# Gate and up weights of the experts: split in slices during the first layer and fetched ready from DRAM; first expert products in the last iteration

## The chip, the cores and the metric

The kernel runs on one core of one Trainium2 chip. The metric is the device time of one execution in microseconds; several runs are taken and the median is compared. The engines of the core are TensorE (PE), VectorE (DVE), ScalarE (ACT), GpSimd (POOL) and SyncE (SP, which here only issues DMAs).

## What is computed

An audio tower in three steps, all in float32. Tokens: 128 sequences of 46 patches of 512 values are embedded to 256 and normalised. Then two retention layers, then a mixture of 8 experts of which each token takes 2. The core of the reference:

```python
h = layernorm(patches @ W.T + b) * gamma + beta
for i in range(2):                                   # retention layers
    xn = layer_norm(x, ln1)
    heads = retention(xn, Wq[i], Wk[i], Wv[i])       # 8 heads of 32, decay mask, no softmax
    x = swish(xn @ Wg[i]) * group_norm(heads) @ Wo[i] + x
    x = gelu(layer_norm(x, ln2) @ ffn_w1[i]) @ ffn_w2[i] + x
xf = layernorm(h + x)                                # experts
probs = softmax(xf @ router_w.T); top-2 gates kept
for e in range(8):
    gate, up = split((xf * dense_gate[:, e]) @ gate_up_w[e].T)
    out += (silu(gate) * up) @ down_w[e].T
```

## The kernel before, in words

The 5888 tokens are cut into 16 blocks of 368 (8 sequences). The two layers are a software pipeline: iteration n (from -1 to 34, `ITERATIONS`) runs stages of different blocks side by side, by the table `STAGES`. "attend" works on block n, "mix" (output projection) on block n-1, "feed" (the 256-1024-256 network) on n-2, "finish" and "route" (final normalisation, router) on n-3, "place" and "scatter" (rows written to DRAM by expert) on n-4. Iterations 0 to 15 belong to the first layer and also embed the next block; 16 to 31 to the second. `ITEMS` is 32 and `LAST` is 34, so n = 32 to 34 have ever fewer stages. Each engine has its own program with this iteration as a Python function, so the order on every engine is written out by hand, and a PSUM bank of each product is fixed in `BANKS`; an engine waits on `filled` and `emptied` semaphores of the bank. The order of products on PE is `group_order`: q, k, embed, yT, xn2T, v, g, wo, ffn1(0), xfT, ffn1(1), logits, scores, ffn1(2), ffn1(3), y, ffn1(4..7), ffn2(0..1), xnT, ffn2(2), prefix. The third part of wo and ffn1(1) both have bank 2.

Products that need more than one pass are computed in halves: a weight or an activation is split into `hi` (rounded to fp32r, an ACT copy) and `lo` (the rest, a DVE or POOL subtraction), and three products hi*hi, lo*hi, hi*lo are added.

On DVE an iteration of the first layer runs in this order: the two `sine_product`s (L1331, they wait for the swapped q and k by DMA), then for "embed" the addition of the bias (`hb`, L1220), its statistics (L1167, L1171), L1369, and L1373, which ends with `h_ready`; then the two gates of "attend" (L1381), the statistics of `hb` again, `add("wo", ...)` which writes `x_mid` (L1220) and frees banks 1, 3, 2, the statistics of `x_mid`, `hid_lo(0)` and so on.

The experts: the rows of each expert are cut into tiles of 128; 99 tiles in all (`TILES`). `tab` holds each tile's expert and first row. It is made in two steps: `first_table` in n = 33 for the first `SAFE` tiles, whose rows are scattered early (`EARLY` blocks), and `tell_tiles(SAFE, ...)` when the last block is placed. A tile t with buffer u goes through SP `load_tile`, DVE `prepare_rows`, PE `turn_in`, ACT `front` (hi), DVE `rows_lo`, PE `gate_up` (L862), ACT `swish`, DVE `hidden` (L1583), PE `turn_hidden` (L869), DVE `hidden_turned`, PE `down` (L882), ACT `back`, POOL `add_tile` (adds the rows to the output in DRAM, L1766). These tiles start behind the iterations, in loops over pairs (`even`, `odd`).

The gate and up weights of an expert are 2048 columns of each partition (1 MB), the down weights 1024 (0.5 MB). Before, SP loads them raw in n = 33 and 34 (`load_expert`, L596 and L597; some issues come earlier on the time axis, as SP runs ahead), ACT copies the hi half (`split_experts`, L1084) and DVE subtracts (L1499); POOL passes on the arrival of the down weights behind all iterations. `w_e` lies over buffers of the layers, which is why the loads wait for these.

The last block's way: DVE adds and measures `hb`, POOL makes the root, ACT normalises (L1011), PE turns (xfT) and multiplies (logits), DVE subtracts the maximum (`shift_logits`), POOL takes the power (L1726), DVE chooses (`choose(0)` to `choose(11)`), PE counts (`prefix`), DVE places, POOL scatters.

Of the kernel before, what the change touches and what calls it, by code (L numbers as in the profile page):

```python
# [14 lines left out]
P = 128  # L15
# [15 lines left out]
EARLY = 14  # L31
# [20 lines left out]
DN = EC * D  # L52
RAW = 1024
# [84 lines left out]
def group_order():  # L138
# [17 lines left out]
    for c in range(DC):  # L156
        yield "route", ("xfT", c)
    yield "feed", ("ffn1", 1)
# [11 lines left out]
    for c in range(DC):  # L170
# [5 lines left out]
BANKS = {"q": (1, 3), "k": (0, 2), "embed": (4, 5, 6), "yT": (1, 3), "xn2T": (0, 2), "v": (4, 7), "g": (5, 6), "wo": (1, 3, 2), "xfT": (4, 7),  # L176
         "logits": (0,), "scores": (4, 5, 6, 7), "y": (0, 2), "ffn1": (0, 2, 1, 3, 4, 5, 6, 7), "ffn2": (1, 3, 6), "xnT": (4, 5), "prefix": (7,)}


def plan_ring():  # L180
# [4 lines left out]
    for n in ITERATIONS:  # L185
        for stage, key in group_order():
            if Iteration(n).has(stage) and (n, key[0]) != (LAST, "prefix"):
                plan[n, key] = (where[key], uses[where[key]])
                uses[where[key]] += 1
# [3 lines left out]
def build(nc, x_d, w_tok_d, w_att_d, w_f1_d, w_f2_d, w_rt_d, w_gu_d, w_dn_d, fm_d, tm_d, rope_d, decay_d, sq_d, small_d, out_d):  # L193
    rows_d = nc.dram_tensor("expert_rows", [SLOTS, ROW], F32).ap()
    h_d = nc.dram_tensor("embedded", [TOKENS, D], F32).ap()
    xr_d = nc.dram_tensor("between_layers", [TOKENS, D], F32).ap()

    with ExitStack() as ctx:
# [31 lines left out]
        resid_xf = sb("resid_xf", [P, 3 * D + 6 * ROW])  # L230
        resid = resid_xf[:, 0:3 * D].rearrange("p (j d) -> p j d", d=D)
        xf_both = resid_xf[:, 3 * D:].rearrange("p (k j d) -> p k j d", k=2, d=ROW)
# [63 lines left out]
        xfT = buf("xfT", [P, DC, 3 * P])  # L296
        hb = buf("hb", [P, 3, D])
# [22 lines left out]
        e_hid = two_later("e_hid", [P, EFF])  # L320
        e_hidT = two_later("e_hidT", [P, EC, P])
# [12 lines left out]
        past = sb("past", [P, SAFE * EXPERTS], where=later)  # L334
        tile_e = sb("tile_e", [P, SAFE], where=later)
        tile_c = sb("tile_c", [P, SAFE], where=later)
        tile_f = sb("tile_f", [P, 2, SAFE], where=later)

# [60 lines left out]
        raw_gu_in = [sem(f"raw_gu_in{e}") for e in range(EXPERTS)]  # L399
        gu_hi, gu_split = sem("gu_hi"), sem("gu_split")  # L400
        last_counted, last_placed = sem("last_counted"), sem("last_placed")
        dn_in = [sem(f"dn_in{e}") for e in range(EXPERTS)]
        dn_ready = sem("dn_ready")
# [61 lines left out]

        def rows_of(dram, blk):
# [14 lines left out]
        def _(sp):  # L481
# [20 lines left out]
            def iteration(it):  # L502
                w = Waits(sp, it)
                for q, late in ((6, -3), (8, 0), (10, 2)):
                    if it.n == BLOCKS + late:
                        load_pieces(q)
# [5 lines left out]
                if it.has("finish"):  # L512
# [8 lines left out]
                    load(sp, h_d, it.block("finish"), hb, h_back.sem)  # L521
                if it.n == ITEMS + 1:
# [7 lines left out]
                    for e in range(3):  # L530
                        load_expert(e)
                if it.n == LAST:
# [1329 lines left out]
```

## Time and profile before

| | |
|---|---|
| median of 3 runs | 1878.31 us (1878.24 to 1885.6) |
| profiled execution, device time | 1878.29 us |
| its span, first to last instruction | 1876.5 us |
| mean granted clock of TensorE | 0.967 |
| PE busy | 1770.3 us (94%) |
| DVE, ACT, POOL busy | 1192.8, 887.4, 948.1 us (64%, 47%, 51%) |
| share of the chain that ended last | PE 78%, DVE 10%, ACT 4%, issue 3% |

Read it so: busy is the time in which an engine executed instructions; the granted clock is 1.00 for 2.4 GHz and 0.50 for 1.2 GHz. The chain that ended last is followed back from the last instruction, at each step to what released it. In all rows times are us from the start of the span unless "ns" is said; an engine's name with "ld" is TensorE's weight load, one with "q" is its queue of DMA issues.

### The profile page before, as it was taken

The numbers are of one execution on the slowest core, as the hardware profiler recorded it, in microseconds if no ns is written. First come the engines' busy times: TensorE is split into PE (matmuls) and PEld (weight loads), VectorE is DVE, ScalarE is ACT, GpSimd is POOL, SyncE is SP. The second block draws the span as 40 slices with busy tenths as digits, with TensorE's granted clock in tenths as the row PEclk, the third lists the DMA queues.
The fourth block names the chain that finished last, engine by engine and source line by source line (L and its number), as shares of the span: only waits on it lengthen the run. The fifth ranks groups of instructions, "written<-read, shape, count | busy, mean of one in ns | idle before, by whom it ended". The sixth has DMA issues, their size and how long they took to land.

```text
span 1876.5 us, 49919 instructions
## 1 busy us (share of the span) xinstructions
PE 1770.3 (94%) x18254; PEld 1624.2 (87%) x18255; DVE 1192.8 (64%) x3314; ACT 887.4 (47%) x1850; POOL 948.1 (51%) x996
## 2 busy tenths in 40 slices
PE   5799999999999998999999999988699999999996
PEld 4699889999999998999999999988588888888885
DVE  5757666756766657677778777777664444444442
ACT  3355445545555554656665666656322222222221
POOL 4444443344543454578877777765463333333333
PEclk8799999999999999999999999998799999999998
DMA  6111111122120121112222212215543333333332
GB/s 213 50 66 66 58 50 50 50 70 70 59 73 34 47 76 64 42 63 71 79 72 67 75 59 83 73 53 188 189 92 51 51 51 51 51 51 51 52 52 32
DMA packets 85155, 131.18 MB, mean 70 GB/s; under 512 B 10608, under 2 KB 67056, under 8 KB 83952
## 3 DMA queue, kind: packets, MB, share of 16 engines
q1 hardware_dynamic: 64464, 98.44, 16.0%
q0 software_dynamic: 19248, 26.56, 8.3%
q10 hardware_dynamic: 1264, 3.67, 0.5%
q8 instruction: 128, 2.10, 0.5%
q14 instruction: 51, 0.42, 0.1%
HBM read 58.79 MB, written 45.71 MB: 56 GB/s over the span
## 4 chain that ended last, share of the span: by engine, by line
PE 78%; DVE 10%; ACT 4%; issue 3%; POOL 2%; DMA 2%; SPq 0%; POOLq 0%; DVEq 0%; ACTq 0%
PE ps L669 22%; PE ps L862 15%; PE ps L707 13%; PE ps L882 9%; PE ps L654 8%; PE ps L806 3%; PE ps L869 2%; DVE hb L1373 2%; PE ps L787 2%; PE ps L677 2%; DVE stat_embed L1167 2%; PE ps L848 1%; DVE hb L1369 1%; DVE x_mid L1220 1%; ACT xfT L972 1%
## 5 line engine op out<-in xcount | busy, mean ns | idle before, releaser
L862 PE MATMUL ps<-w_e,e_inT 128*128 x1188 | 316.4, 416 | 7.0 <-DVE w_e L1499 4.8
L669 PE MATMUL ps<-xn2T,w_f 128*128 128x368 f32 x1536 | 304.0, 347 | 9.1 <-POOL xn2T L1682 3.1
L707 PE MATMUL ps<-w_f,hid 128*128 128x256 f32 (+1 forms) x2304 | 287.6, 282 | 3.5 <-ACT hid L977 3.4
L707 PEld LDWEIGHTS ps<-w_f,hid 128*128 128x128 f32 (+1 forms) x2304 | 277.9, 184 | 6.2 <-ACT hid L977 6.2
L669 PEld LDWEIGHTS ps<-xn2T,w_f 128*128 128x128 f32 x1536 | 264.3, 193 | 20.4 <-DVE x_mid L1220 6.7
L862 PEld LDWEIGHTS ps<-w_e,e_inT 128*128 128x128 f32 x1188 | 226.6, 191 | 58.3 <-issue 7.6
L1207 DVE TENSOR_TENSOR hid<-hid_whole,hid 128x368 fp32r<-128x368 f32 x256 | 145.4, 570 | 135.1 <-ACT hid_whole L972 134.8
L669 PE MATMUL ps<-xnT,w_att 128*128 128x368 f32 x1152 | 222.8, 349 | 6.8 <-DVE w_f L1202 4.4
L1583 DVE SCALAR_TENSOR_TENSOR e_hid<-ps,e_gate,e_act 128x512 f32<-128x512 f32 x99 | 74.3, 751 | 223.1 <-PE ps L862 222.8
L669 PEld LDWEIGHTS ps<-xnT,w_att 128*128 128x128 f32 x1152 | 206.9, 197 | 9.5 <-DVE w_f L1202 4.6
L1766 POOL DMA_INDIRECT out<-e_out,index x99 | 155.6, 1572 | 105.4 <-POOL index L1762 57.4
L977 ACT ACTIVATE hid<-ps 128x368 fp32r<-128x368 f32 x256 | 122.9, 480 | 165.1 <-PE ps L669 161.9
L1682 POOL TENSOR_TENSOR xnT<-xnT_whole,xnT 128x368 fp32r<-128x368 f32 x64 | 56.9, 909 | 277.1 <-ACT xnT_whole L972 277.1
L882 PE MATMUL ps<-w_e,e_hidT 128*128 x792 | 187.6, 380 | 2.3 <-DVE running L1486 1.4
L1689 POOL TENSOR_TENSOR qkr<-qk,rope 128x368 f32<-128x368 f32 x128 | 125.0, 1002 | 69.8 <-ACT qk L972 69.6
L882 PEld LDWEIGHTS ps<-w_e,e_hidT 128*128 128x128 f32 x792 | 142.7, 190 | 18.4 <-issue 3.1
L1331 DVE TENSOR_TENSOR swapped_qk<-swapped_qk,rope 128x736 f32<-128x736 f32 x64 | 71.2, 1118 | 120.9 <-DMA swapped_qk<-qk 120.9
L1762 POOL COPY index<-token_of 128x1 int32 (+1 forms) x99 | 28.8, 291 | 218.9 <-DMA out<-e_out,index 166.0
L972 ACT ACTIVATE hid_whole<-ps 128x368 f32<-128x368 f32 x256 | 123.1, 481 | 0.3 <-DVE hid L1207 0.3
L1715 POOL TENSOR_TENSOR qkr<-qkr,swapped_qk 128x368 f32<-128x368 f32 x128 | 122.3, 985 | 1.4 <-DVE swapped_qk L1331 1.4
L972 ACT ACTIVATE qk<-ps 128x368 f32<-128x368 f32 x128 | 58.1, 477 | 131.4 <-PE ps L669 130.9
L1742 POOL DMA_INDIRECT expert_rows<-resid_xf,pos_i x96 | 100.6, 1047 | 29.8 <-issue 27.1
(199 smaller groups left out, 3177.2 us busy)
## 6 DMA issues: line engine op xcount, KB each, us to landing
swapped_qk<-qk SPq DMA_DIRECT2D x128, 184.0 KB, 2.2
e_in<-expert_rows SPq DMA_DIRECT2D x99, 132.5 KB, 2.1
patches<-in_x SPq DMA_DIRECT2D x16, 736.0 KB, 4.2
w_e<-in_w_gu SPq DMA_DIRECT2D x8, 1024.0 KB, 7.6
embedded<-hb SPq DMA_DIRECT2D x16, 256.0 KB, 2.2
between_layers<-x_mid SPq DMA_DIRECT2D x16, 256.0 KB, 2.2
x_in<-between_layers SPq DMA_DIRECT2D x16, 256.0 KB, 2.7
hb<-embedded SPq DMA_DIRECT2D x16, 256.0 KB
```

The costliest lines, as they stand in the source:

```text
L654: last = pe.matmul(out, a, b, start=n == 0, stop=n == len(pairs) - 1)
L669: last = pe.matmul(out, a, b, start=k == c == 0, stop=k == 2 and c == n - 1)
L707: return pe.matmul(out[0:m, 0:D], hid[:, z, f, j * P:j * P + m], w_f2[:, x, f], start=k == f == 0, stop=k == 2 and f == FC - 1)
L862: last = pe.matmul(ps[:, 1 + 2 * n + u, :], e_inT[u][:, x, c], w_e[:, bass.ds(e, 1), at:at + EFF].rearrange("p a n -> p (a n)"), start=k = ...
L882: last = pe.matmul(ps[:, 7, 0:D], e_hidT[u][:, f], w_e_raw[:, bass.ds(e, 1), at:at + D].rearrange("p a n -> p (a n)"), start=f == 0, stop= ...
L972: act.activation(out, bk[0:rows, 0:cols], func, **kw).then_inc(free, 1)
L977: act.activation(out, by_seq(bk[:, 0:BLOCK]) if key[0] == "xnT" else bk[:, 0:BLOCK], func, **kw).then_inc(hi_ready["hid" if key[0] == "ffn ...
L1207: dve.tensor_tensor(hid[:, 1, f], hid_whole[:, f % 3], hid[:, 0, f].bitcast(F32), ALU.subtract).then_inc(lo_ready["hid"].sem, 1)
L1689: signal("attend", pool.tensor_tensor(qkr[:, n].rearrange("p (q t) -> p q t", t=SEQ), qk[:, n].rearrange("p (q t) -> p q t", t=SEQ), cosin ...
L1715: pool.tensor_tensor(qkr[:, n], qkr[:, n], swapped_qk[:, n], ALU.add).then_inc(rotated.sem, 1)
L1742: pool.indirect_dma_start(rows_d, bass.IndirectOffsetOnAxis(pos_i[0:m, n:n + 1], 0), xf[it.parity("scatter")][0:m, j], None).then_inc(scat ...
L1766: pool.indirect_dma_start(out_d, bass.IndirectOffsetOnAxis(index[u][:], 0), e_out[u][:], None, compute_op=ALU.add).then_inc(e_added[u].sem ...
```

## The change

1. Gate and up weights are split in the first layer. `gu_d` is two new arrays in DRAM (hi and lo). 11 slices of 1536 columns (the last of 1024) go through `resid_xf`, which is free in the first layer: ACT loads slice k at the end of iteration k+1 (`load_slice`), in iteration k+2 ACT copies hi (`slice_hi_part`, ahead of v), DVE subtracts lo (`slice_lo_part`, ahead of the gates), and ACT stores both halves (`store_slice`, between gelu(2) and gelu(3)).
2. `load_expert` fetches hi, lo and the down weights (2.5 MB per expert instead of 1.5). SP issues experts 0 to 2 in n = 32, 3 and 4 in n = 33; ACT issues 5 to 7 in n = 34 behind the normalisation. `split_experts` is gone on both engines. POOL passes arrivals on (`weights_ready`): 0 to 3 at the end of n = 33, 4 to 7 in n = 34 between the scatter and the power.
3. The first tiles move forward. `EARLY` is 13 instead of 14 (`SAFE` 66 instead of 72), tiles 0 and 1 are loaded and prepared in n = 33, tile 0 is turned there, and in n = 34 PE computes gate_up(0) and gate_up(1) ahead of the last block's transposes, which go to other banks (`last_xfT`, 6 and 7). DVE does `rows_lo(1, 0)` behind the statistics of `hb`.
4. The last block's choice and placing move one pair of tiles later on DVE, PE and POOL. `hidden` writes in place into `e_act`; the scratch of the tables moves into other buffers to make room for `xfT` and `hb` outside the overlaid part.

```diff
+SLICE = 1536
+SLICES = -(-EXPERTS * GU // SLICE)
-EARLY = 14
+EARLY = 13
@@ sync, iteration
+                        sp.wait_ge(slice_out, 32 * SLICES)
...
+                if it.n == ITEMS:
+
+                    for half in range(2):
+                        left(w, ("y", half), back=1)
+                        apart()
+                    for e in range(3):
+                        load_expert(sp, e)
                 if it.n == ITEMS + 1:
...
-                    for e in range(3):
-                        load_expert(e)
-                if it.n == LAST:
-
-                    full(w, ("ffn1", 7), back=1)
-                    apart()
-                    load_expert(4)
+                    load_expert(sp, 3)
                     sp.wait_ge(tab_ready, 1)
                     sp.wait_ge(scattered.sem, 96 * EARLY)
                     load_tile(0, 0)
                     load_tile(1, 1)
-                    full(w, ("ffn2", 2), back=1)
+                    full(w, ("ffn1", 7))
                     apart()
-                    load_expert(5)
-                    load_expert(6)
+                    load_expert(sp, 4)
@@ helper
+        def load_expert(queue, e):
+
+            for part in range(2):
+                queue.dma_start(w_e_raw[:, e, part * GU:(part + 1) * GU], gu_d[part][:, e * GU:(e + 1) * GU]).then_inc(e_w_in[e], 16)
+            queue.dma_start(w_e_raw[:, e, 2 * GU:2 * GU + DN], w_dn_d[:, e].rearrange("p c n -> p (c n)")).then_inc(e_w_in[e], 16)
@@ tensor, iteration
                 if it.n == LAST:
-                    turn_in(0, 0)
+                    pe.wait_ge(tab_ready, 1)
+                    pe.wait_ge(e_lo_ready[0].sem, 1)
+                    turn_in(1, 0)
+                    gate_up(0, 0, 0)
+                    gate_up(1, 1, 0)
                 if it.has("route"):
                     w.next(xf_ready)
...
+                if it.n == LAST:
+                    turn_hidden(0, 0)
...
+                if it.n == ITEMS + 1:
+                    left(w, ("logits", 0))
+                    turn_in(0, 0)
                 if it.has("feed"):
                     ffn2((2,))
@@ scalar, iteration
+                if it.n == LAST:
+                    front(1, 0)
+                    swish(0, 0)
                 if it.has("finish"):
...
                 if it.n == LAST:
-                    front(0, 0)
+                    full(w, ("ffn2", 2), back=1)
+                    for e in range(5, EXPERTS):
+                        load_expert(act, e)
+                if it.n - 2 in range(SLICES):
+                    slice_hi_part(it.n - 2)
...
+                if it.n == LAST:
+                    swish(1, 0)
...
                 gelu(2)
+                if it.n - 2 in range(SLICES):
+                    store_slice(it.n - 2)
                 gelu(3)
...
+                if it.n - 1 in range(SLICES):
+                    load_slice(it.n - 1)
                 if it.n == ITEMS + 1:
-                    split_experts(3, 5)
+                    front(0, 0)
@@ vector, iteration
+                if it.n - 2 in range(SLICES):
+                    slice_lo_part(it.n - 2)
                 if it.has("attend"):
                     for c in range(DC):
                         w.next(tanh_ready)
...
+                if it.n == ITEMS + 1:
+                    dve.wait_ge(tab_ready, 1)
+                    prepare_rows(0, 0, 0)
                 group_norm(0)
...
                 if it.n == ITEMS + 1:
-                    split_experts(3, 4)
+                    prepare_rows(1, 1, 0)
...
+            def slice_lo_part(k):
+
+                _, hi, raw_here = slice_of(k)
+                dve.wait_ge(slice_hi, k + 1)
+                dve.tensor_tensor(raw_here.bitcast(F32R), raw_here, hi, ALU.subtract).then_inc(slice_lo, 1)
@@ gpsimd, iteration
                     w.next(routed_ready)
                     pool.sem_inc(fence, 1)
                     scatter(it, range(6))
+                    weights_ready(4, EXPERTS)
                 if it.has("route"):
                     w.next(shifted)
...
+            def weights_ready(first, end):
+
+                for e in range(first, end):
+                    pool.wait_ge(e_w_in[e], 48)
+                    pool.sem_inc(e_w_ready, 1)
```

## Rows read from the trace of the kernel before

**Rows 1.** The page: busy time by engine, and granted clock in 40 slices.

```profile
PE 1770.3 (94%) x18254; PEld 1624.2 (87%) x18255; DVE 1192.8 (64%) x3314; ACT 887.4 (47%) x1850; POOL 948.1 (51%) x996
...
PEclk8799999999999999999999999998799999999998
```

**Rows 2.** Time by stretch: from:to, length, busy and instructions per engine, PEclk, DMA share, GB/s.

```profile
1320.00:1353.00 33.00, 17.09 (x56) 13.12 (x55) 20.12 (x46) 13.42 (x17) 14.72 (x11) 0.64 0.58 201
1330.00:1332.00 2.00, 1.25 (x7) 0.88 (x5) 0.78 (x4) 2.00 (x4) 1.39 (x3) 0.50 1.01 420
1400.00:1800.00 400.00, 400.00 (x2008) 338.57 (x2007) 198.50 (x542) 112.63 (x232) 146.57 (x157) 1.00 0.33 52
```

**Rows 3.** The chain that ended last, 297 to 376: start, length, engine and line.

```profile
306.65 0.44 DVE hb L1220
...
313.31 0.97 DVE gates_yT L1381 x2
...
315.73 0.98 DVE x_mid L1220 x3
...
316.75 1.28 PE ps L669 x6
...
356.38 1.28 PE ps L669 x6
```

**Rows 4.** Who waited for whom, 136 to 616: total us, times, longest.

```profile
PEld ps L669 <- DVE x_mid L1220: 5.8, 12, 1.1
...
PEld ps L787 <- POOL qkr L1715: 2.9, 11, 0.3
```

**Rows 5.** GpSimd in order of time, 309 to 319: start, length, operation, count.

```profile
311.94 2.27 POOL L1682 TENSOR_TENSOR xn2T<-xn2T_whole,xn2T 128x368 fp32r<-128x368 f32 x2
314.17 3.77 POOL L1715 TENSOR_TENSOR qkr<-qkr,swapped_qk 128x368 f32<-128x368 f32 x4
```

**Rows 6.** Single lines of code: duration in ns, min/median/max, and forms.

```profile
L1084 ACT ACTIVATE w_e<-w_e x8: 1897/1907/1919, 1292.4 to 1341.7; 128x2048 fp32r<-128x2048 f32 x8
L1499 DVE TENSOR_TENSOR w_e<-w_e x8: 2278/2286/2319, 1296.6 to 1343.6; 128x2048 fp32r<-128x2048 f32 x8
...
L1202 DVE TENSOR_TENSOR w_att<-resid_xf,w_att x2: 1226/1226/1226, 641.4 to 644.9; 128x1024 fp32r<-128x1024 f32 x2
...
L1373 DVE SCALAR_TENSOR_TENSOR hb<-hb,rstd_embed,tm x48: 479/1193/1204, 19.9 to 589.3; 128x256 f32<-128x256 f32 x32, 112x256 f32<-112x256 f32 x16
...
L1331 DVE TENSOR_TENSOR swapped_qk<-swapped_qk,rope x64: 910/926/1785, 36.3 to 1231.4; 128x736 f32<-128x736 f32 x64
```

**Rows 7.** TensorE in order of time: two gaps ahead of an instruction.

```profile
242.12 0.28 PE L806 MATMUL ps<-v,pt 46*46 46x32 f32 x1 [2.36 <-issue]
...
744.75 1.41 PE L787 MATMUL ps<-qkr 32*46 32x46 f32 x128 [1.67 <-POOL qkr L1715]
```

**Rows 8.** Time by stretch behind these two gaps, columns as in rows 2.

```profile
242.00:244.00 2.00, 1.88 (x6) 1.81 (x7) 0.00 (x0) 0.60 (x1) 0.00 (x0) 0.50 0.04 8
244.00:246.00 2.00, 2.00 (x9) 2.00 (x9) 0.54 (x1) 1.42 (x4) 0.00 (x0) 0.64 0.00 0
744.00:746.00 2.00, 1.25 (x128) 1.25 (x128) 1.09 (x1) 0.00 (x0) 1.92 (x3) 1.00 0.58 196
```

**Rows 9.** The chain that ended last, 1240 to 1420.

```profile
1334.05 7.62 DMA w_e<-in_w_gu
...
1346.12 5.42 PE ps L862 x12
...
1361.76 1.73 PE ps L882 x8
1363.49 2.79 PE ps L862 x12
```

**Rows 10.** SyncE's DMA issues for gate and up weights: ns, min/median/max.

```profile
L596 SPq DMA_DIRECT2D w_e<-in_w_gu x8: 333/367/1687, 1278.4 to 1334.1; - x8
```

**Rows 11.** GpSimd in order of time around 1335.

```profile
1335.41 5.52 POOL L1726 TENSOR_TENSOR prob<-euler,lg 128x24 f32<-128x24 f32 x1
```

More of the change, by code:

```diff
@@ L157, in group_order @@
         yield "route", ("xfT", c)
+    for c in range(DC):
+        yield "route", ("last_xfT", c)
     yield "feed", ("ffn1", 1)
@@ L186, in plan_ring @@
         for stage, key in group_order():
-            if Iteration(n).has(stage) and (n, key[0]) != (LAST, "prefix"):
+            if Iteration(n).has(stage) and key[0] not in other_keys(n):
                 plan[n, key] = (where[key], uses[where[key]])
@@ L319, in build @@
         e_act = two_later("e_act", [P, EFF])
-        e_hid = two_later("e_hid", [P, EFF])
-        e_hidT = two_later("e_hidT", [P, EC, P])
+        e_hidT_both = sb("e_hidT", [P, 2, EC, P], where=later)
+        e_hidT = [e_hidT_both[:, u] for u in range(2)]
         e_out = two_later("e_out", [P, D])
@@ L642, in iteration @@
                     pe.wait_ge(w_o_in, 16)
-                order = (key for stage, key in group_order() if it.has(stage) and (it.n, key[0]) != (LAST, "prefix"))
+                order = (key for stage, key in group_order() if it.has(stage) and key[0] not in other_keys(it.n))
                 def start(key):
@@ L767, in iteration @@
                     for c in range(DC):
-                        turn(("xfT", c), xf[it.parity("route")], tiles)
+                        turn(("xfT", c) if it.n < LAST else ("last_xfT", c), xf[it.parity("route")], tiles)
+                if it.n == LAST:
+                    turn_hidden(0, 0)
                 if it.has("feed"):
@@ L771, in iteration @@
                 if it.has("route"):
-                    left(w, ("xfT", DC - 1))
                     if it.n == LAST:
-                        pe.wait_ge(e_lo_ready[0].sem, 1)
+                        left(w, ("last_xfT", DC - 1))
+                        pe.wait_ge(e_lo_ready[1].sem, 1)
+                    else:
+                        left(w, ("xfT", DC - 1))
                     bk, done = start(("logits", 0))
@@ L919, in _ @@
             pe.wait_ge(last_placed, 1)
-            odd(0)
-            with pe.Fori(1, SAFE // 2 - 2) as i:
+            odd(1)
+            with pe.Fori(2, SAFE // 2 - 2) as i:
                 even(i)
@@ L1047, in iteration @@
                     for c in range(DC):
[L1048 removed]
+                        leave(("xfT", c) if it.n < LAST else ("last_xfT", c), xfT[:, c, 0:BLOCK], ACT.Identity, scale=fm[:, 6, 0, c:c + 1], bias=fm[:, 6, 1, c:c + 1])
+                if it.n == LAST:
+                    swish(1, 0)
                 gelu(1)
```

166 lines of the change are left out of this document (75 added, 91 removed).

## The prediction

> **What bounds the kernel now.** The profiled execution took 1878.29 us, of which the span is 1876.5; the runs shown have a median of 1878.31, so a difference in the span is a difference in the median. I read first the page: TensorE (PE) is busy 94% of the span, and and the digits of the granted clock are full but for single slices at the start, before the middle, and around slices 28 to 30 [rows 1]. Between layers and experts there is a hole: from 1320 to 1353 us PE is busy only 17 of 33 us at a mean granted clock of 0.64, and behind it, from 1400 to 1800 us, it is busy all the time at clock 1.00 [rows 2]. That hole is what the change is built around. The second view is the chain of work that ended last, over one iteration of the first layer. It is the view that decides here. In the busy stretch PE looks saturated, but the chain does not stay on PE. It leaves it when the embedding product ends (306.65), runs through VectorE (DVE) for ten us without a pause (layer norm of the embedding, the two gates at 313.31, the statistics, the three additions of the output projection at 315.73) and comes back to PE only at 316.75, with ffn1(1) [rows 3]. The waits say the same: over 12 iterations PE's weight load at L669 waited 12 times for x_mid, 5.8 us in all [rows 4]. The cause is in the code: ffn1(1) and the third part of "wo" share PSUM bank 2, so PE can't start ffn1(1) before DVE has added that part. So in every iteration of the first layer DVE has no slack at all between the embedding and x_mid, though it is only two thirds busy.
>
> **Part 1, the slices in the first layer (n = 2 to 12, 11 of them).** Each iteration gains one copy on ScalarE (ACT), one subtraction on DVE of 1536 columns, and three DMAs from ACT's queue. 16384 columns in slices of 1536 are ten of 1536 and one of 1024.
> The subtraction is put in front of the two gates, that is in the middle of the DVE chain just described. Its price without disturbance: 2048 columns take 2.286 us (L1499), 1024 take 1.226 (L1202) [rows 6]; linear between them, 1536 take 1.76 us. Nothing covers it. Behind it on DVE are queued the gates, the embedding's statistics and the additions that free bank 2; PE waits for the last. At that place GpSimd (POOL) runs six 128x368 tensor_tensors back to back, from 311.94 to 317.94 [rows 5]. What a DVE instruction with two SBUF inputs then costs is seen in L1373, at worst 1204 ns and in the median 1193, against 479 at best, and in L1331, 1785 against 910 [rows 6]: 0.7 to 0.9 us more, once per instruction. I take 0.7 (L1373 stands directly ahead of the slice). Bounds: 0 and 0.9. That makes 10 x 2.46 + 1 x 1.93 = 26.5 us.
> The Trainium skill, "VectorE: DVE Perf Modes", section "Two Vector instructions with no wait between them", speaks of a second SBUF read interface that is shared with GpSimd and through which the second tensor input is read. By that rule the slice would wait as L1373 does, and the sum would be 26.5; by the undisturbed rows alone it would be 10 x 1.76 + 1.23 = 18.8.
> What is given back: PE now waits about 0.27 us for POOL's qkr at each scores (2.9 us in 11) [rows 4]. PE comes there later by the same 2.4 us, POOL by 1.8 at most, so this wait goes: -3 us. The sum of delays is then 23.5 us.
> The rest of the part I take at nothing. ACT's copy of 1536 columns takes at most the 1.91 us of 2048 columns and some 1.5 in proportion [rows 6]; it stands ahead of "v" and the two tanh, which delays the tanh to about 314.6, before the slice on DVE ends (315.8). It is covered by the slice itself; without this cover the gates would wait up to 1.3 us for the tanh. The load of the next slice is issued when ACT waits for the next q, the two stores between two gelus, some 0.9 us of issue by the rows of SyncE's (SP's) queue [rows 10], of which ffn2 sees nothing as it starts 4 us later.
> **What the longer gap does to the clock.** PE stands idle ahead of ffn1(1) for 0.5 + 2.4 = 2.9 us, once per iteration. The nearest rows: after a gap of 2.36 us at 242 the granted clock went from 1.00 to 0.50 (1.2 GHz) from 242 to about 245.4; after one of 1.67 us at 744.75 it stayed at 1.00 [rows 7, 8]; the gap here is longer than the longer of the two, but of work behind it we know only that ffn1(1) and scores follow. At 0.50 for 3.4 us PE loses 1.7 us at most. The bounds of this term are 0 and 11 x 1.7 = 19 us. I take half of the iterations at 1.5 us: 8 us. First layer in all: +31.5 us, between +16 and +45.
>
> **Part 2, the change of the stage (n = 32 to 34).** Removed are eight copies (1.9 us) and eight subtractions (2.3 us) of full experts [rows 6], and above all the wait for expert 7's gate and up weights (7.62 us), its copy and its subtraction ahead of the second tile's products [rows 9]. PE gets turn_in(1), gate_up(0) and gate_up(1) before the last block's transposes, when it now waits for DVE. Full speed of four gate_ups (2.8 us each), two downs (1.7 each) [rows 9] and, by my estimate, 4 us of transposes and logits would be 19 us against 43 from 1320 to gate_up(4) at 1363.5, so 24 us is the most that can be won. I expect little of it, because three new waits come:
> (a) ACT issues the nine DMAs of experts 5 to 7 (7.9 MB) between normalise (ends about 1330) and the last xfT. SP's issues of the same size took 0.37 us in the median and 1.69 at most [rows 10]. So 3.5 us at least, and some 12 at worst (the first few quick, the others at 1.69); I take 4.5. Behind them on ACT are queued last_xfT, swish(1) and the residual rows; PE's logits and SP wait for these.
> (b) SP stores the residual rows before it loads tile 2; DVE takes tile 2's rows only after shift_logits. Worked out forward: normalise done 1329.5, nine issues 1334, xfT 1335.5, swish 1336.2, residual 1337.8, store and register load 1339.5, rows landed 1342, DVE 1343.3, turned and copied 1344.5, gate_up(2) at 1345. PE is idle ahead of it from 1339, so gate_up(2) takes 5.4 us as the one at 1346.12 does [rows 9]; gate_up(4) follows at about 1359, 4 us earlier than now.
> (c) weights_ready(4, 8) stands on POOL ahead of the power for the last block. Its weights are issued from 1330 on; at the 420 GB/s that the DMA engines reached [rows 2], 7.9 MB take 19 us more and land at about 1352, with the scatter and the tiles between them 1355. The power takes 5.5 us [rows 11]: probabilities at 1359 to 1361. DVE's choose waits for it, and behind choose the low half of tile 4. It would be wanted at 1357.5: 2 to 3 us are given back.
> The sum of part 2: -4 + 3 = -1 us, between -6 and +8. The Trainium skill, "DMA: Bandwidth & Descriptors", section "Issuing engines are not separate DMA queues", says that DMAs of different issuing engines interleave on the same 16 DMA engines. By that rule ACT's queue brings no bandwidth, and 2.6 MB per expert instead of 1.5 would cost its full time; a queue with bandwidth of its own would make (c) vanish and part 2 -4 us.
> The prefix stall of the last block stays what it is, one pair of tiles later; SAFE falls from 72 to 66, which is still 30 pairs away.
>
> **The sum.** 1878.3 + 31.5 - 1 = 1908.8; I say 1908 us.
>
> **Rivals** (beside the forecast).
> 1. The slice costs only its own length: no waiting for POOL, no lower clock. For it: L1499 varied only from 2278 to 2319 ns. Against: it never stood beside a run of POOL's tensor_tensors. 1878.3 + 18.8 - 3 - 1 = 1893.
> 2. ACT's queue chokes: the nine issues take 12 us, all of (b) moves by 8 us and gate_up(4) comes 4 us later than now. With the first layer as forecast, 1878.3 + 31.5 + 6 = 1916.
> 3. The other side: the hole is really filled, and the slices hide. The place is the DVE chain between L1373 and x_mid: if the slice fell into a pause of DVE, nothing of it would reach PE, and part 2 alone would remain, -4 us (1874), or up to -24 (1854) if tile 2 came as early as tile 1. It decides from the point where PE's first layer loses less per iteration than 1/11 of what the hole gives back. For it: 33 us with PE half idle. Against: the chain shows no pause there in any iteration seen.
> 4. The clock falls in all 11 iterations: 1878.3 + 23.5 + 19 - 1 = 1920.
>
> **How the numbers follow.** Forecast 0.45, rival 1 0.22, rival 2 0.08, rival 4 0.13, rival 3 0.12. From 1892 to 1922 reach forecast, rivals 1, 2 and 4; rival 3 is left out. A measurement of this kernel can tell 0.5% (9.4 us) from no change. Rival 3 splits into 0.08 within it and 0.04 faster; everything else is slower.
>
> **What the profile after would show.** Slice right: the distance from one ffn1(1) to the next in the first layer is 2.2 us or more above the 39.6 of now (316.75 to 356.38 [rows 3]) for n = 2 to 12, and back at 39.6 in n = 13; PE's wait for x_mid grows from 0.5 to nearly 3 us; the subtraction's row shows 2.4 us, or 1.76 if rival 1 holds. Clock: 0.50 behind these gaps. Part 2: the stretch from the end of n = 33 to gate_up(4), 43 us now, is 42. (a) is wrong if ACT's nine issues take under 4 us, (c) if POOL's power starts before expert 7 has landed. The forecast is wrong as a whole if the first layer keeps its 39.6 us.

## The result, and the profile after

The kernel after took 1911.31 us (median of 1902.13 to 1912.13), the kernel before beside it 1880.08: ratio 1.015, 95% interval 1.0111 to 1.0189: slower by 1.5%. The profiled execution took 1912.13 us, its span is 1910.2 (+33.7).

The page, answering to [rows 1]: TensorE's busy time is the same to 0.3 us, so what was added is time in which it stands still.

```profile
PE 1770.6 (93%) x18254; PEld 1628.4 (85%) x18255; DVE 1194.9 (63%) x3317; ACT 885.2 (46%) x1853; POOL 959.8 (50%) x996
...
PEclk8799999999999999999999999998799999999998
```

Time by stretch, answering to [rows 2] (33 us later). The hole between layers and experts is still there, and TensorE does less in it than before: 10.7 of 33 us instead of 17.1. What fills it is traffic, 312 GB/s instead of 201.

```profile
1353.00:1386.00 33.00, 10.73 (x49) 8.50 (x50) 6.98 (x30) 7.19 (x12) 7.57 (x9) 0.71 0.80 312
1440.00:1840.00 400.00, 400.00 (x2022) 340.40 (x2020) 200.60 (x546) 113.03 (x233) 149.90 (x160) 1.00 0.34 53
```

The chain that ended last in an iteration of the first layer, answering to [rows 3]. Between the embedding's normalise (L1373, now L1400) and the gates stands the slice (L1528), with nothing beside it that could cover it.

```profile
326.90 2.40 DVE hb L1400 x3
329.30 0.88 issue
330.18 0.46 DVE resid_xf L1528
...
331.85 0.97 DVE gates_yT L1410 x2
...
334.27 0.98 DVE x_mid L1251 x3
...
335.29 1.27 PE ps L672 x6
```

Who waited for whom, 136 to 616, answering to [rows 4], with two further lines on idle time of TensorE for which the profile shows no releaser ("issue").

```profile
PEld ps L672 <- DVE x_mid L1251: 21.2, 11, 2.3
...
PE ps L672 <- issue: 5.6, 3, 3.3
...
PE ps L817 <- issue: 5.4, 2, 5.1
...
PEld ps L798 <- POOL qkr L1746: 2.9, 11, 0.3
```

The wait for x_mid has become 21.2 us instead of 5.8. The wait for GpSimd's qkr is the same 2.9. GpSimd in order of time beside the slice, in the iteration of the chain above (answering to [rows 5]), and the slice's subtraction by line, in ns, min/median/max:

```profile
328.82 3.94 POOL L1713 TENSOR_TENSOR xn2T<-xn2T_whole,xn2T 128x368 fp32r<-128x368 f32 x2
332.72 3.76 POOL L1746 TENSOR_TENSOR qkr<-qkr,swapped_qk 128x368 f32<-128x368 f32 x4
```

```profile
L1528 DVE TENSOR_TENSOR resid_xf<-resid_xf x11: 1211/1745/1747, 111.1 to 538.8; 128x1536 fp32r<-128x1536 f32 x10, 128x1024 fp32r<-128x1024 f32 x1
```

The slice on VectorE took 1.745 us all ten times (1.211 for the last, short one), never 2.4. GpSimd's two xn2T instructions took 3.94 us instead of 2.27: it was GpSimd that waited. All of it is in the second of the two, which takes 2.82 us beside each of the ten full slices, 2.29 beside the short one, and 1.16 without a slice.

TensorE's gaps, in order of time, and stretches of 2 us around the first (answering to [rows 7, 8]), then one of 6 us behind the third:

```profile
252.42 0.28 PE L817 MATMUL ps<-v,pt 46*46 46x32 f32 x1 [5.11 <-issue]
...
300.94 3.55 PE L672 MATMUL ps<-xn2T,w_f 128*128 128x368 f32 x13 [3.33 <-issue]
...
419.61 1.28 PE L672 MATMUL ps<-xn2T,w_f 128*128 128x368 f32 x6 [1.74 <-DVE x_mid L1251]
```

```profile
246.00:248.00 2.00, 1.31 (x122) 1.20 (x110) 0.80 (x3) 1.22 (x3) 0.00 (x0) 1.00 0.99 396
248.00:250.00 2.00, 0.00 (x0) 0.00 (x0) 0.00 (x0) 0.00 (x0) 0.00 (x0) 1.00 0.73 292
250.00:252.00 2.00, 0.00 (x0) 0.00 (x0) 0.00 (x0) 0.00 (x0) 0.00 (x0) 0.62 0.03 8
252.00:254.00 2.00, 1.58 (x5) 1.52 (x6) 0.00 (x0) 0.60 (x1) 0.00 (x0) 0.50 0.03 8
...
420.00:426.00 6.00, 6.00 (x178) 5.42 (x180) 4.21 (x13) 1.95 (x5) 3.72 (x6) 0.72 0.09 35
```

At 242 the kernel before had a stall of 2.36 us at the same instruction; now it is 5.11. It begins while the slice's two stores move at 396 GB/s, and no engine works in it. Behind it the clock is 0.50, as it was then. The third gap is the new x_mid wait, 1.74 us on TensorE.

Two of the signs that the prediction named are read here. From one ffn1(1) to the next it is 41.0 us in an undisturbed iteration (461.83 to 502.79), 1.3 above the 39.6 of before and not 2.2 or more. And the subtraction's row shows 1.745, near the 1.76 of rival 1, not 2.4.

The chain at the end of the layers, answering to [rows 9]:

```profile
1347.43 10.05 DMA hb<-embedded
...
1362.84 0.45 ACTq L479
...
1366.91 0.47 ACTq L480
...
1372.72 12.03 DMA e_in<-expert_rows
...
1387.13 4.58 PE ps L876 x12
...
1397.52 1.73 PE ps L895 x8
1399.25 2.77 PE ps L876 x12
```

gate_up(4) starts at 1399.25 instead of 1363.49. And GpSimd's power, answering to [rows 11]:

```profile
1387.52 4.20 POOL L1758 TENSOR_TENSOR prob<-euler,lg 128x24 f32<-128x24 f32 x1 [17.82 <-DMA w_e<-in_w_dn]
```

To place the 33.7 us I took from each kernel's trace the start of the first ffn1(0) matmul of three iterations: n = 2 (ahead of the first subtraction), n = 14 (behind the last slice) and n = 32 (ahead of the rebuilt end). The three distances are the three stages; the experiments below stand in the same table.

| kernel | n=2 | n=14 | n=32 | span | first layer (2 to 14) | middle (14 to 32) | end (32 to last) |
|---|---|---|---|---|---|---|---|
| before | 111.36 | 592.44 | 1270.07 | 1876.5 | 481.1 | 677.6 | 606.4 |
| after | 113.09 | 621.96 | 1302.66 | 1910.2 | 508.9 | 680.7 | 607.5 |
| after, again | 112.26 | 618.61 | 1291.99 | 1897.8 | 506.4 | 673.4 | 605.8 |
| no slices | 111.36 | 591.99 | 1266.13 | 1874.4 | 480.6 | 674.1 | 608.3 |
| pause | 112.51 | 602.88 | 1280.25 | 1888.2 | 490.4 | 677.4 | 608.0 |
| no traffic | 112.95 | 612.37 | 1291.80 | 1899.7 | 499.4 | 679.4 | 607.9 |
| pause, early stores | 113.19 | 592.72 | 1271.71 | 1879.2 | 479.5 | 679.0 | 607.5 |
| + power first | 111.58 | 590.91 | 1276.23 | 1883.4 | 479.3 | 685.3 | 607.2 |
| + hb first | 112.94 | 592.55 | 1268.04 | 1871.6 | 479.6 | 675.5 | 603.6 |
| + experts later | 109.81 | 588.24 | 1260.83 | 1862.7 | 478.4 | 672.6 | 601.9 |
| + both | 111.79 | 590.47 | 1269.59 | 1867.3 | 478.7 | 679.1 | 597.7 |
| + both, singly | 112.97 | 590.60 | 1267.76 | 1863.0 | 477.6 | 677.2 | 595.2 |

Of the 33.7 us, 27.8 are in the first layer, 3.1 in the middle, 1.1 at the end and 1.7 ahead of n = 2. No edit changes the work of the middle, and yet it lies anywhere between 672.6 and 685.3. Single executions differ there mostly by how often the clock falls: it was at the lower level for 20 us in the shortest of them and for 48 us in the longest. So the stages outside it say more about an edit than the span does. Each row is one execution: the same kernel twice (after, and again) gave 508.9 and 506.4 us in the first layer, 607.5 and 605.8 at the end, so a difference of 2 us between two rows is not yet one between two kernels.

### The profile page after: what moved, and what is told of

Its sections match the earlier page's. It is cut to its first block, busy times and chain, and to the rows that moved or that the text cites. A ratio compares the mean times of both kernels' runs of the same rounds, so it can differ in the third digit from the quotient of the medians.

```text
span 1910.2 us, 49801 instructions
## 1 busy us (share of the span) xinstructions
PE 1770.6 (93%) x18254; PEld 1628.4 (85%) x18255; DVE 1194.9 (63%) x3317; ACT 885.2 (46%) x1853; POOL 959.8 (50%) x996
## 4 chain that ended last, share of the span: by engine, by line
PE 74%; DVE 10%; issue 4%; ACT 4%; DMA 3%; POOL 3%; SPq 1%; ACTq 0%; POOLq 0%; DVEq 0%
PE ps L672 22%; PE ps L876 14%; PE ps L710 13%; PE ps L895 9%; PE ps L657 7%; PE ps L817 3%; PE ps L883 2%; PE ps L798 2%; DVE hb L1400 2%; DVE stat_embed L1198 2%; PE ps L680 2%; PE ps L862 1%; DVE hb L1396 1%; POOL qkr L1720 1%; DVE x_mid L1251 1%
## 5 line engine op out<-in xcount | busy, mean ns | idle before, releaser
L672 PE MATMUL ps<-xn2T,w_f 128*128 128x368 f32 x1536 | 311.4, 353 | 31.4 <-DVE x_mid L1251 19.7
L876 PE MATMUL ps<-w_e,e_inT 128*128 x1188 | 310.5, 410 | 3.5 <-DVE e_inT L1622 2.1
L672 PEld LDWEIGHTS ps<-xn2T,w_f 128*128 128x128 f32 x1536 | 271.1, 198 | 43.4 <-DVE x_mid L1251 23.9
L1613 DVE SCALAR_TENSOR_TENSOR e_act<-ps,e_gate,e_act 128x512 f32<-128x512 f32 x99 | 74.3, 751 | 216.2 <-PE ps L876 215.9
L1127 ACT ACTIVATE e_act<-ps,e_gate 128x512 f32<-128x512 f32 x99 | 68.1, 688 | 96.8 <-PE ps L876 96.8
## 6 DMA issues: line engine op xcount, KB each, us to landing
e_in<-expert_rows SPq DMA_DIRECT2D x99, 132.5 KB, 2.1
```

What stands on the lines that cost most here:

```text
L672: last = pe.matmul(out, a, b, start=k == c == 0, stop=k == 2 and c == n - 1)
L876: last = pe.matmul(ps[:, 1 + 2 * n + u, :], e_inT[u][:, x, c], w_e[:, bass.ds(e, 1), at:at + EFF].rearrange("p a n -> p (a n)"), start=k = ...
L1613: dve.scalar_tensor_tensor(e_act[u][:], ps[:, 3 + u, :], e_gate[u][:], e_act[u][:], ALU.mult, ALU.mult).then_inc(e_hid_ready[u].sem, 1)
```

## The experiments

### Without the slices

```diff
-    queue.dma_start(w_e_raw[...part...], gu_d[part][:, e * GU:(e + 1) * GU])
+    queue.dma_start(w_e_raw[...part...], w_gu_d[:, e])     # both parts
...
-    slice_hi_part, store_slice, slice_lo_part, load_slice
```

> The changed kernel without any slice: no load, copy, subtraction or store of one in the first layer; the experts' two parts are both read from the raw gate and up weights, so the parts of the expert product are not the right ones, only their number and size are. Theory (first layer pays +32.7 us, the last iterations about +1 in all): 1880 us, 1877 to 1884, with ffn1(1) to ffn1(1) back at 39.4 to 40 us and the clock's low stretches as before. Rival (the new order of the last iterations costs on its own): 1890 or more, with n=33's prefix at about 1320 and gate_up(4) later than 1370.

The lines of the diff with names alone stand for their calls in the iterations. Both halves of a weight are the raw one here, of the same size, so the results are not those of the reference.

Measured: 1880.08 us, ratio 0.9998 (0.9982 to 1.0014). First layer 480.6 us, end 608.3. So the rebuilt end alone makes no difference that can be measured, with 1.9 us more in its stage than before: all that can be measured of the loss comes from the slices.

### The subtraction in VectorE's pause

```diff
 DVE
+    if it.n - 2 in range(SLICES):
+        slice_lo_part(it.n - 2)
     sine_product(0)
...
-    if it.n - 2 in range(SLICES):
-        slice_lo_part(it.n - 2)      # ahead of the gates
 ACT
+    load_slice(it.n - 1)             # ahead of the embedding's last normalise
...
-    load_slice(it.n - 1)             # behind leave_normed("turn")
+    slice_hi_part(it.n - 1)
```

> Same slices, same DMAs; only VectorE's subtraction is moved from ahead of the gates into its pause of about 7 us at the start of an iteration (load and copy are moved half an iteration ahead for it). Theory (1.67 us per iteration on the chain to x_mid, 11 times, 18.4 us): 1893 us, 1889 to 1897; the first layer's weight wait for x_mid back to 0.4 to 0.5 us, PE's issue stalls of 3 to 5 us behind the stores' traffic still there. Rival (the subtraction is hidden anyway, and all 33 us are traffic and clock): 1909 to 1913.

Measured: 1890.32 us, ratio 1.0049 (1.0028 to 1.0069), a little under the expected 1893. First layer 490.4 us: 18.5 less than after. Its waits, 136 to 616, and one gap of TensorE in order of time:

```profile
PE ps L817 <- issue: 5.7, 3, 4.8
...
PEld ps L672 <- DVE x_mid L1251: 5.6, 12, 1.1
...
PE ps L672 <- issue: 4.9, 3, 3.3
```

```profile
291.60 4.45 PE L672 MATMUL ps<-xn2T,w_f 128*128 128x368 f32 x14 [3.25 <-issue]
```

The wait for x_mid is what it was before the change, with the same subtraction, copy and DMAs in each iteration. The issue stalls of TensorE, 10.6 us in all, are nearly the 11.0 of the changed kernel. The two are separate causes.

### Without the slices' traffic

```diff
-    load_slice(it.n - 1)                       # n = 1 to 11
+    load_slice(0)                              # n = 1 only
-    store_slice(it.n - 2)
...
-    _, hi, raw_here = slice_of(k)
+    _, hi, raw_here = slice_of(0)
```

> The changed kernel without the slices' traffic: one slice is loaded once, ScalarE's copy and VectorE's subtraction run on it 11 times where they stood, nothing is stored, and the experts' two parts are read from the raw weights (their values are not the right ones). Theory (stalls of PE's instruction fetch behind the stores, 9 us, and the clock that falls behind them, 5 us, come from the traffic; the chain's 18.4 us do not): 1897 us, 1893 to 1900, with no issue stall over 1.5 us in the first layer that the kernel before lacks. Rival (the stalls come from where the code lies, not from the traffic): 1908 to 1912.

Measured: 1899.45 us, ratio 1.0099 (1.0075 to 1.0124). First layer 499.4 us, that is 18.8 more than without slices, all of it copy and subtraction and what follows from them (one fall of the clock more, 3.4 us at half speed). The results are again not those of the reference, as the halves are raw weights. Waits, 136 to 616:

```profile
PEld ps L672 <- DVE x_mid L1250: 21.9, 12, 2.1
...
PE ps L817 <- issue: 3.0, 2, 2.2
...
PE ps L672 <- issue: 0.8, 1, 0.8
```

As expected, the only issue stall over 1.5 us is the one that the kernel before has too (2.2 us here, 2.36 there). The one of 5 us and the one of 3.3 are gone, though the code is nearly where it was.

### Pause, and the stores 12 us earlier

```diff
 ACT
     leave_normed("feed", "xn2T", ...)
+    if it.n - 2 in range(SLICES):
+        store_slice(it.n - 2)
...
     gelu(2)
-    if it.n - 2 in range(SLICES):
-        store_slice(it.n - 2)
```

> As the kernel with the subtraction in the pause, and the two stores issued behind the xn2T leaves, some 12 us earlier in the iteration than behind the third gelu, so that their traffic is over before the second half of the feed products begins. Theory (fetch of PE's instructions some 11 us behind ffn1(1) is what the stores held up): 1881 us, 1877 to 1886, nearly all of the first layer's loss gone, no stall over 2.5 us. Rival (the stalls follow the traffic wherever it is put): 1890 to 1895 with stalls of 3 to 5 us at other places. Third: the stores hold up the patches' load or the stores of embedded rows, seen as a DMA wait of VectorE or PE: over 1895.

Measured: 1881.05 us, ratio 1.000 (0.9985 to 1.0014). First layer 479.5 us. The two stores of this iteration are issued at 225.54 and 225.90, 7 us ahead of its ffn1(0) at 232.70; in the kernel after it was 244.77 and 245.13, 7 us behind ffn1(0) at 237.80. So they stand 14 us earlier. The stall at the same instruction, in order of time, and the stretches behind it:

```profile
242.69 0.23 PE L817 MATMUL ps<-v,pt 46*46 46x32 f32 x1 [2.09 <-issue]
```

```profile
240.00:242.00 2.00, 0.60 (x54) 0.49 (x46) 0.52 (x2) 0.60 (x1) 0.00 (x0) 1.00 0.03 8
242.00:244.00 2.00, 1.31 (x7) 1.27 (x8) 0.00 (x0) 0.60 (x1) 0.00 (x0) 0.90 0.04 8
244.00:246.00 2.00, 2.00 (x8) 2.00 (x7) 0.54 (x1) 1.51 (x4) 0.00 (x0) 0.50 0.00 0
```

This is the run that settles the first layer. All slices, all bytes and all instructions of the change are there, and it costs nothing that can be measured. TensorE's issue stalls are 2.8 us in all. Its only difference to the pause kernel is where 1.5 MB of stores stand, and that is worth 10.8 us of first layer.

### The router's power ahead of the wait for experts

From here on the kernel with pause and early stores is the base, so each edit is compared with its ratio of 1.000 and its end stage of 607.5. The kernel before took 1876.41 us beside these runs, 4.8 less than beside the base, so their times are read against that.

```diff
 POOL, n = LAST
-    weights_ready(4, EXPERTS)
     pool.tensor_tensor(prob, euler, lg, ALU.pow)
+    weights_ready(4, EXPERTS)
```

> The kernel with pause and early stores (1881 us), and GpSimd's wait for experts 4 to 7 put behind the router's power instead of ahead of it. Theory (the power is wanted only behind tile 3's rows, and those are later than the last expert's landing, as tile 2's load stands in the same traffic): no change, 1881 us within 2. Rival (the prediction's item c: 2 to 3 us go back): 1878 to 1879.

Measured: 1876.62 us against 1876.41 of before on the same chip, ratio 0.9996 (0.9983 to 1.0009); end 607.2. In this kernel the power starts at 1345.41, in the base at 1356.22. Counted from the start of n = 32 of each (1276.23 and 1271.71) that is 69.2 and 84.5 us, so 15 us earlier, and nothing came of it:

```profile
1345.41 4.20 POOL L1757 TENSOR_TENSOR prob<-euler,lg 128x24 f32<-128x24 f32 x1 [2.33 <-DVE lg L1499]
```

### hb ahead of expert 4

```diff
 SP
-    load_expert(sp, 4)               # n = 33
...
     load(sp, h_d, it.block("finish"), hb, h_back.sem)
+    if it.n == LAST:
+        full(w, ("ffn1", 7), back=1)
+        load_expert(sp, 4)
```

> The kernel with pause and early stores, and in the last iteration the load of the embedded rows (hb) ahead of expert 4's three loads on the SP queue. Theory (its 9.5 to 10 us to landing are the queue of 2.6 MB ahead of it, and the router's chain waits for it): hb lands some 7 us earlier, and ScalarE's normalise comes 3 to 5 us earlier, bound then by the first product of tile 0 ahead of it: 1877 us, 1874 to 1879. Rival (experts 5 to 7 and tile 2 then queue behind expert 4 and take it back): 1880 to 1882.

Measured: 1874.65 us, ratio 0.9987 (0.9972 to 1.0001); end 603.6 us, 3.9 less than the base. In its chain the load of hb is gone: VectorE's addition follows its own last x_mid. Tile 2's load has kept its length, but it starts earlier, so the gain is not taken back.

```profile
1318.62 0.42 DVE x_mid L1252
1319.07 0.97 DVE hb L1341
...
1334.19 11.73 DMA e_in<-expert_rows
```

### Experts 5 to 7 later

```diff
 ACT, n = LAST
-    for e in range(5, EXPERTS): load_expert(act, e)
 ACT, tiles
     swish(0, 1)
+    load_expert(act, 5)
...
+    for i in range(2):
+        swish(0, i + 2)
+        load_expert(act, 6 + i)
...
-    with act.Fori(0, TILES // 2 - 2) as i:
+    with act.Fori(2, TILES // 2 - 2) as i:
```

> The kernel with pause and early stores, and the loads of experts 5, 6 and 7 spread over the first tiles (ScalarE issues one behind the first, third and fifth swish of the loops, so behind the loads of tiles 2 and 3), GpSimd waiting for them a few tiles later and for expert 4 behind the power. Theory (tile 2's 12 us to landing are the 7.9 MB issued ahead of it): lands in 2 to 4 us, PE's gap of 14 us ahead of tile 2 shrinks by 8 to 9, 1872.5 us, 1870 to 1876. Rival (the later tiles' loads now stand behind the experts, or the issues on ScalarE slow the loop): 1878 to 1884.

Measured: 1869.45 us, ratio 0.9966 (0.9949 to 0.9983); end 601.9, 5.6 less than the base, against 8 to 9 expected, and 7.0 below before. The diff leaves out GpSimd's part: its wait for expert 4 stands behind the power, that for experts 5 to 7 behind tile 5's accumulation. The chain shows both the gain and the start of what is given back:

```profile
1329.03 2.29 DMA e_in<-expert_rows
...
1348.19 8.86 DMA out<-e_out,index
...
1358.46 8.64 DMA out<-e_out,index
```

Tile 2's rows land in 2.29 us instead of 11.9. But the accumulation of finished tiles into DRAM now stands behind the experts' 2.6 MB, and as each waits for the one before it, two of them in a row become the chain. So a part of the rival came true beside the theory.

How much is given back, and where, the starts of gate_up tell, counted from n = 32 of each kernel. Tile 2's comes 10.9 us earlier than in the base (72.9 and 83.8). From tile 11 on it is 8.9 us, as expected, and still 8.9 at the last tile (573.6 and 582.5). The other 3.3 us are lost behind it. The two late accumulations leave GpSimd a tile behind: from tile 4 on it issues one 5 to 6 us after the tile's result is ready, in the base 0.8 to 1.9. One accumulation with what GpSimd does between two takes 4.9 to 5.1 us (3.8 of them to landing), and TensorE takes 5.15 us a tile. So the lag is hardly made good in over 80 tiles (6.4 us at tile 8, 5.0 at tile 90), and at the end GpSimd has six accumulations in a row to finish, in the base four. GpSimd's waits, 1500 to 1700, first in the base, then here:

```profile
POOL index L1797 <- DMA out<-e_out,index: 62.3, 26, 2.5
POOL index L1797 <- DVE token_of L1602: 28.5, 12, 2.4
```

```profile
POOL index L1805 <- DMA out<-e_out,index: 94.8, 38, 2.6
```

### All of it

> All of it in one: subtraction in the pause, early stores, hb ahead of expert 4, experts 5 to 7 spread. Theory: gains of the two add, 12 us below the kernel with pause and early stores: 1869 us, 1865 to 1873, faster than before by 0.6%. Rival (both gains are the same wait, seen twice): 1873 to 1876.

Measured: 1867.21 us, ratio 0.9946 (0.9929 to 0.9963); end 597.7. The gains add: 9.8 us below the base's end, with 3.9 and 5.6 alone. Against before on this chip (1876.41) it is 9.2 us, not the 12 expected, for the reason just seen: the last gate_up starts 13.0 us earlier than in the base, and GpSimd's accumulations, again a tile behind, take 3.2 of them back.

### One load for each pair of tiles

```diff
     swish(0, 1)
+    load_expert(act, 5, (0,))
...
+    for i in range(8):
+        swish(0, i + 2)
+        load_expert(act, 5 + (i + 1) // 3, ((i + 1) % 3,))
```

> The kernel with everything in one, but the nine loads of experts 5 to 7 issued singly, one behind the first swish of every pair of tiles, so that no more than 1 MB is ahead of a tile's accumulation into DRAM. Theory (in the kernel with everything, two to three accumulations take 9 us each behind 2.6 MB and hold up the loop by 4 to 5 us): those come back to about 4 to 6 us, from the first gate_up of tile 0 to the end 541 us instead of 545.7; 1863.5 us against that kernel's 1867, 1860 to 1867, 0.7% below before. Rival (the loop has slack for them): the same 1867.

Measured: 1865.09 us, ratio 0.9943 (0.9929 to 0.9958). From gate_up of tile 0, at 1320.08, to the end of the span, 1863.0, it is 542.9 us, and 545.7 in the kernel with everything: over half of what was expected, and in the end stage 2.5 us (595.2 against 597.7). The two medians are not told apart by their intervals. No accumulation stands in its chain from 1340 to 1420 any more, but by tile 16 GpSimd is 5.6 us behind all the same, as single accumulations of 5.2 to 5.9 us still occur, and the last 3.3 us are lost here too. It is the fastest of the study, 0.57% below before. It rests on a fairly even spread of tokens over experts, as these inputs have it: a tile of experts 5 to 7 among the first 22 would wait for weights whose arrival GpSimd passes on only behind tile 21. The changed kernel has the same limit for tile 0, as ScalarE handles that ahead of these loads.

### The changed kernel again

> The changed kernel once more, beside the others on the same chip: 1908 to 1912 us, or 1.015 to 1.018 times the kernel before.

Measured: 1902.04 us against 1876.61 of before, ratio 1.0135 (1.012 to 1.015). The time was missed, 6 us under the range; the ratio is a little below that of the first measurement, whose interval it overlaps. First layer 506.4 us, 25 above the 481.1 of before, with the same gaps: 5.14 us at 250.97 and 2.98 us at 299.21.

## Why the prediction was right, and where it wasn't

**The sum.** 1908 us were predicted, 1911.31 measured, and the main cause, a VectorE chain without slack, is shown by three runs. But that the sum came so near is in part luck, as its errors cancel. The slice was put 5 us too high (23.5, measured 18.8) and the clock 3 (8, measured 5). TensorE's stalls, some 7 us, were missing, and the end was 2 off (-1, measured +1.1). The second measurement of the same kernel, 25.4 us above before, lies 5 under the 30.5 of the sum.

**The slice on the path** (predicted 23.5 us). The mechanism is right. With copy and subtraction alone the first layer grows by 18.8 us (no traffic against no slices), with the subtraction in the pause 18.5 us go. The term was oversized by its two corrections. The 0.7 us per slice for waiting on GpSimd did not come: 1.745 us each, against 1.76 by the interpolation. And the 3 us of qkr that were to be given back did not come either (2.9 in 11, as before). Both fail by one step: the contention was real, but I gave it to the wrong engine. GpSimd's xn2T became 3.94 - 2.27 = 1.67 us longer, that is by the length of a slice, so its qkr came later by as much as TensorE did: the last qkr ends 1.19 us behind the start of ffn1(1) in both (317.94 and 316.75 before, 336.48 and 335.29 after). The Trainium skill, "SBUF — State Buffer", section "🔬 SBUF: two separate sides", says that VectorE, with two SBUF inputs, and GpSimd hold the shared port pair for a whole instruction and that whoever starts first gets it. That one side is held up for the whole of the other's instruction the trace bears out (1.745 us undisturbed on one side, 1.67 us more on the other). Who started first it doesn't tell: GpSimd's second xn2T is recorded from 329.94, the slice from 330.18, both before the last L1400 ends at 330.26. The prediction had taken from the rows of L1373 that it must be VectorE that waits. Rival 1 had the length of the slice right, but gave the same 3 us back that didn't come; its 1893 us also lacks the stalls below and the clock.

**The clock behind the longer gap** (predicted 8 us, from half of the iterations). The size is near, the cause is wrong. To count it, I add (1 - clock) / 0.5 x 2 us over stretches of 2 us between 100 and 640: 3.4 us at the lower level before, 13.6 after, 10.3 in the second execution. At half speed this costs at most half of it, so 5.1 us more than before, and 3.4 in the second. Of the gaps ahead of ffn1(1), 1.73 to 1.74 us but for one of 2.04 and the last of 1.20, one of eleven (419.61) had a fall behind it, none of eleven in the second execution, and one of eleven (286.35) in the kernel without traffic. The fall at 419.61 lasted 3.4 us, so it cost 1.7 at most, as the prediction had it. The other falls stand behind the issue stalls, at 250 and 300. With early stores, where only the old stall is left, the count is 3.4 us, as before. The gap was also overestimated, 2.9 us against 1.73 on TensorE: near to the 1.67 of [rows 7] behind which the clock had stayed up.

**What was missing: TensorE without instructions.** In the first layer (136 to 616) its issue stalls are 11.0 us (5.6 + 5.4), and 4.2 before. They grow only when the stores' traffic lies there: 10.8 us of first layer between the two kernels that differ in that alone. The waits name no releaser, but the trace has a DMA queue of kind "instruction"; its packets, MB and share around the stall, 236 to 246 in the kernel before and 244 to 258 in the kernel after:

```profile
q8 instruction: 2, 0.03, 1.5%
```

```profile
q8 instruction: 2, 0.03, 0.8%
```

So instructions arrive just there in both, and in the kernel after beside the stores. The times of the single packets in the traces show that the stall is the wait for one of them:

| kernel | packet before it, start | this packet, start to landing | TensorE goes on | its stall |
|---|---|---|---|---|
| before | 235.62 | 239.47 to 240.75 | 242.12 | 2.36 |
| after | 243.16 | 250.12 to 251.07 | 252.42 | 5.11 |
| no traffic | 243.83 | 247.21 to 248.65 | 250.02 | 2.21 |
| pause | 236.32 | 242.69 to 243.63 | 245.04 | 4.83 |
| pause, early stores | 236.46 | 240.30 to 241.25 | 242.69 | 2.09 |

TensorE goes on 1.35 to 1.44 us behind the landing each time, and the packet comes 3.4 to 3.9 us behind the one before it, but 6.4 to 7.0 where the stores lie between. In the kernel after it starts as the last packet of the stores ends, at 250.12; the stall of 3.33 us ahead of 300.94 is the same, with a packet that starts at 298.53 as the stores end at 298.54. So the stores hold up TensorE's instruction fetch. From 245 to 249.5 there are only the stores' packets, from 249.5 to 251.5 the fetch:

```profile
q10 hardware_dynamic: 280, 1.56, 86.3%
```

```profile
q8 instruction: 1, 0.02, 3.0%
```

The Trainium skill, "Runtime: NRT & Kernel Launch", section "🔬 Instruction fetch mechanics", says that each sequencer fetches its instructions in blocks of 16 KiB through a DMA queue of its own; two packets with 0.03 MB in all agree. The prediction took the stores at nothing but their issue on ScalarE. It had the row: a stall of 2.36 us with "issue" as its releaser stood in [rows 7], and I read it only as a gap of known length, for the clock, and did not ask what it was.

**Does it add up?** 18.8 for the chain and 10.8 for the stores are 29.6, and 27.8 were measured (25.3 the second time), where the prediction had 31.5. By TensorE's own waits, 136 to 616, it is 16.3 more for x_mid (17.9 and 1.6), 6.8 for the issue stalls and 5.1 for the clock: 28.2.

**The end.** Predicted -1 us, with gate_up(4) 4 us earlier and 3 given back; in the trace it comes 3.0 us later (from n = 33's prefix on TensorE, 1319.89 before and 1352.62 after: 43.6 and 46.6 us), and 2.0 are won from there to the end (513.0 and 511.0 us), as the tiles follow each other at 5.15 us instead of 5.18, for which no run shows the reason. With 0.1 ahead of the prefix the sum is +1.1.
- (a) ScalarE's nine issues: predicted 4.5 us, measured 4.5 (1362.84 to 1367.38).
- (b) This is the step that failed: "rows landed" 2.5 us behind their issue. They took 12.03, as they stand behind the experts' traffic issued at (a). The prediction itself had these 7.9 MB under way until 1352, in item (c), and did not apply it to the load in (b); what it quoted from the Trainium skill, "DMA: Bandwidth & Descriptors", section "Issuing engines are not separate DMA queues", that DMAs of different engines share the DMA engines, is shown here: 12.03 us with the traffic, 2.29 when it comes later. The load of hb has the same fault one queue earlier: 10.05 us behind expert 4.
- (c) The power starts at 1387.52 behind the last expert's landing, which is 1354.8 on the clock of before (32.7 earlier), where 1355 was predicted. But it costs nothing: with it 15 us earlier the end is 607.2 against 607.5. Once tile 2 is late, "choose" has time.

**Rivals.** 2 (issues of 12 us) is out by (a), though gate_up(4) came 3 us later, near the 4 of this rival, by (b). 4 (clock in all eleven) is out: one of 22 gaps. 3, the one for the other side, turned out to be a place and not a fact: its condition, that the slice fall into a pause of VectorE, is what the pause kernel makes true, and then the change costs nothing. Its second half, the filled hole, needed the order of DMAs as well.

## What to carry to other kernels

An engine that is 64% busy can be without slack between two points: place added work by the chain of one iteration, and look for the pause that the same engine has elsewhere in it; here 18 us lay between two places of one instruction. When background transfers are moved early, ask what small load, accumulation or instruction fetch is issued behind them, and keep what is ahead of it to less than the slack of its reader; issue order decided here even across queues. A lag that nothing makes good shows only at the end: ask of each step behind the bottleneck how much faster than it it runs. And read idle time that nothing explains as a resource of its own, as it can grow.

## What the runs showed of the hardware that I had not expected

- TensorE's issue stall at one instruction: 1.6 to 2.4 us in nine kernels without such traffic across it (2.36 before, 2.09 with the stores issued 17 us ahead of it), 4.8 to 5.1 with 1.5 MB of stores at about 400 GB/s across it. It ended 1.3 to 1.4 us behind the landing of a packet of 16 KB of instructions.
- A 128x1536 subtraction on VectorE beside GpSimd's tensor_tensors: 1.745 us, while GpSimd's pair grew by 1.67 us. In the pause it took 1.76, and GpSimd's pair 2.26 as before the change.
- The same rows of 132.5 KB land in 2.3 us, or in 12 us behind 7.9 MB that another queue had been given; the accumulations, 3.8 us in the median, take 8.9 behind 2.6 MB.
- Behind the x_mid gaps of 1.73 us on TensorE the clock fell in 2 of 33 iterations (after, again, no traffic), behind the issue stalls of 2.1 us and more in every one looked at (242 before, 250 and 300 after and again, 242 with early stores). Below that the length of the stall doesn't tell: at the same instruction it fell behind 1.57 and 1.58 us, and not behind 1.93 (everything, singly).
